# A fused audio tower: order of the weight preparation in the pipeline's fill

**Profiler page.** One profiled execution on the slowest core, in us unless ns is written; L12 is line 12 of the kernel. 1 busy time (PEld: TensorE's weight loads), 2 busy tenths in 40 slices (PEclk: granted clock), 3 DMA queues, 4 the chain that ended last, 5 costly groups with the idle time before them and its releaser, 6 DMA issues. The chain is left out here.

```text
span 1706.2 us, 38324 instructions
## 1 busy us (share of the span) xinstructions
PE 1511.4 (89%) x10468; PEld 853.7 (50%) x10468; DVE 1498.2 (88%) x3720; ACT 1338.5 (78%) x2605; POOL 1079.8 (63%) x1742
## 2 busy tenths in 40 slices
PE   1699999999999999999999999999984888888886
PEld 0244545555555555555555555455432666666664
DVE  5478999999999999999999999998845999999996
ACT  2358888888888888888888888888774888888885
POOL 2345666666666566666666666666434777777774
PEclk9999999999999999999999999999996999999998
DMA  3333433333333333343333333333201010101011
GB/s 118 123 102 105 111 90 102 107 99 103 106 94 88 103 105 101 101 112 87 101 102 94 101 104 110 88 101 104 84 3 37 28 36 27 36 27 36 27 36 37
DMA packets 115024, 139.69 MB, mean 82 GB/s; under 512 B 8581, under 2 KB 101349, under 8 KB 114466
## 3 DMA queue, kind: packets, MB, share of 16 engines
q1 hardware_dynamic: 113378, 134.43, 28.2%
q10 hardware_dynamic: 1600, 4.72, 0.7%
HBM read 68.81 MB, written 70.31 MB: 82 GB/s over the span
## 5 line engine op out<-in xcount | busy, mean ns | idle before, releaser
L665 DVE TENSOR_REDUCE maxima<-maxima_ps 125x1 f32<-125x375 f32 x1536 | 791.9, 542 | 56.3 <-PE maxima_ps L433 49.7
L510 ACT ACTIVATE probs<-scores_ps 125x750 f32<-125x750 f32 x768 | 595.4, 791 | 52.4 <-PE scores_ps L450 49.6
L433 PE MATMUL maxima_ps<-k_stack,q_stack 96*125 96x375 bf16 x1536 | 546.3, 360 | 41.1 <-DVE maxima L665 26.2
L433 PEld LDWEIGHTS maxima_ps<-k_stack,q_stack 96*125 96x125 bf16 x1536 | 206.9, 135 | 431.7 <-DVE maxima L665 297.5
L450 PE MATMUL scores_ps<-q_stack,k_stack 99*125 99x375 bf16 x1536 | 376.2, 326 | 1.8 <-ACT probs L510 1.1
L466 PE MATMUL heads_ps<-probs,values 125*32 125x375 f32 x3072 | 322.6, 492 | 0.4 <-ACT heads_sb L517 0.3
L450 PEld LDWEIGHTS scores_ps<-q_stack,k_stack 99*125 99x125 bf16 x1536 | 207.9, 138 | 33.2 <-ACT probs L510 9.1
L1162 PE MATMUL gate_up_ps<-f_gu,f_x_ints_t 128*125 128x512 bf16 x768 | 184.1, 383 | 22.4 <-DVE f_product L1274 21.5
L976 POOL TENSOR_TENSOR attn<-attn,w_vec 125x256 f32<-125x256 f32 x96 | 69.9, 728 | 156.2 <-ACT square_junk L559 156.2
L1218 ACT ACTIVATE f_silu<-gate_up_ps,f_gate_up_scale 125x512 f32<-125x512 f32 x192 | 131.9, 687 | 36.1 <-PE gate_up_ps L1162 29.1
L1274 DVE SCALAR_TENSOR_TENSOR f_product<-gate_up_ps,f_gate_up_scale,f_silu 125x512 f32<-125x512 f32 x192 | 137.0, 745 | 2.9 <-ACT f_silu L1218 0.8
(11 more groups left out here) (129 smaller groups left out, 2568.7 us busy)
## 6 DMA issues: line engine op xcount, KB each, us to landing
q_stack<-q_scratch SPq DMA_DIRECT2D x64, 562.5 KB, 4.6
q_scratch<-parts SPq DMA_DIRECT2D x64, 281.2 KB, 3.0
k_stack<-k_scratch SPq DMA_DIRECT2D x64, 281.2 KB, 5.1
q_scratch<-parts SPq DMA_DIRECT2D x64, 187.5 KB, 3.6
out<-f_result SPq DMA_DIRECT2D x32, 375.0 KB
k_scratch<-parts SPq DMA_DIRECT2D x32, 281.2 KB, 3.2
x_sb<-x SPq DMA_DIRECT2D x32, 187.5 KB, 4.6
k_scratch<-parts SPq DMA_DIRECT2D x32, 187.5 KB, 3.7
```

The source lines that it names most:

```text
L433: nc.tensor.matmul(maxima_ps[0:P, u % 2, 0:T], q_stack[parity][0:ROWS, head, tile_cols(t)], k_stack[parity][0:ROWS, head // 2, :], start=T ...
L510: nc.scalar.activation(probs[:, n % TILES, 2 * k:2 * k + 2, :], scores_ps[0:P, k, :, 0:T], ACT.Exp, scale=float(D) ** -0.5).then_inc(probs ...
L665: nc.vector.tensor_reduce(maxima[:, t, head:head + 1], maxima_ps[0:P, u % 2, 0:T], axis=AX.X, op=ALU.max)\
```

**Old kernel.**

- median of 3 runs: 1707.85 us
- lowest and highest: 1703.64 and 1708.68 us
- profiled execution, its own time: 1708.02 us
- its span: 1706.2 us
- mean granted TensorE clock: 0.985
- busy share: TensorE, VectorE, ScalarE, GpSimd: 89%, 88%, 78%, 63%
- longest groups: VectorE maxima, ScalarE exponentials, TensorE score maxima: 791.9, 595.4, 546.3 us

**Computes.**

```python
def weight_quant(w):
    scale = 1.0 / jnp.clip(jnp.mean(jnp.abs(w)), 1e-05, None)
    return jnp.clip(jnp.round(w * scale), -1, 1) / scale

def reference(x, tok_W, tok_b, wq, bq, wk, bk, wv, bv, wo, bo, ln_g, ln_b, w_gate, w_up, w_down):
    # embedding: xt is x with time first
    fwd = _ewma_scan(xt)
    bwd = _ewma_scan(xt[::-1])[::-1]
    h = jnp.einsum('btc,dc->btd', jnp.moveaxis((fwd + bwd) * 0.5, 0, 1), tok_W) + tok_b
    # attention: 16 query heads, 8 key heads of 16; bitlinear = rmsnorm, act_quant, weight_quant, product
    y = _layernorm(h)
    q, k, v = bitlinear(y, wq, bq), bitlinear(y, wk, bk), bitlinear(y, wv, bv)
    attn = jax.nn.softmax(sim(q, k) / 4, axis=-1)
    h = h + bitlinear(layernorm(attn @ v, ln_g, ln_b), wo, bo)
    # feed-forward, 256 to 1024 and back
    y = _layernorm(h)
    return h + _bitlinear(jax.nn.silu(_bitlinear(y, w_gate)) * _bitlinear(y, w_up), w_down)
```

**Modification.** The first batch's `x`, the embedding weight and the vectors are loaded ahead of the small weights, and the large weights are loaded only once the small ones have arrived. VectorE takes the small totals after the first batch's scans, and scales the small weights in step 7 of iteration -3, after the three embeddings of step 4 to 6. The magnitudes of the large weights are all summed on VectorE (two matrices ahead of iteration -2, one in its step 7), where before ScalarE took two of them in halves; the rounding of the large weights comes at the end of iteration -2, not at its start, and TensorE's matmul of the totals too. The rows of ones are filled by GpSimd at the end of iteration -1, not at the very start.

```diff
--- before.py
+++ after.py
@@ -135,7 +135,6 @@
         wo_f = rows(LATE - 6, 2).rearrange("p (h n) -> p h n", h=HALVES)
         ones = rows(LATE - 7, 1)[:, 0:128]
         sums = sb("sums", [128, 7], FP32)
-        half_sums = sb("half_sums", [128, 4], FP32)
         inverse = sb("inverse", [128, 7], FP32)
         source = {WQ: qkv_f[:, :, 0:E], WK: qkv_f[:, :, E:E + KV], WV: qkv_f[:, :, E + KV:E + 2 * KV], WO: wo_f[:, :, :],
                   WG: gu_f[:, :, 0:INNER], WU: gu_f[:, :, INNER:2 * INNER], WD: down_f[:, :, :]}
@@ -152,7 +151,6 @@
         small_total = sem("w_small_total")
         small_step = sem("w_small_step")
         small_set = sem("w_small_set")
-        big_halves = sem("w_big_halves")
         big_sums = sem("w_big_sums")
         big_total = sem("w_big_total")
         big_scaled = sem("w_big_scaled")
@@ -341,10 +339,10 @@
                 if isinstance(it, int) and it == -EMBED:
                     sp.dma_start(w.tokw[:, :], tokw_t).then_inc(vectors_loaded, 16)
                     sp.dma_start(w.vec[:, :], vectors.broadcast_to((P, vectors.shape[1]))).then_inc(vectors_loaded, 16)
+                    sp.dma_start(qkv_f, qkv_t.rearrange("(h p) n -> p h n", p=128)).then_inc(small_loaded, 16)
+                    sp.dma_start(wo_f, wo_t.rearrange("(h p) n -> p h n", p=128)).then_inc(small_loaded, 16)
                     sp.dma_start(w.qk_bias[:, :], qk_bias).then_inc(vectors_loaded, 16)
 
-            sp.dma_start(qkv_f, qkv_t.rearrange("(h p) n -> p h n", p=128)).then_inc(small_loaded, 16)
-            sp.dma_start(wo_f, wo_t.rearrange("(h p) n -> p h n", p=128)).then_inc(small_loaded, 16)
             run_iterations(sp, iteration)
 
         @block.tensor
@@ -476,8 +474,6 @@
                     nc.tensor.matmul(maxima_ps[:, 0, 0:4], ones, sums[:, 0:4], start=True, stop=True).then_inc(small_total, 1)
                     pe.wait_ge(vectors_loaded, 48)
                 if isinstance(it, int) and it == -PROJECT:
-                    pe.wait_ge(big_sums, 3)
-                    nc.tensor.matmul(maxima_ps[:, 1, 0:3], ones, sums[:, 4:7], start=True, stop=True).then_inc(big_total, 1)
                     pe.wait_ge(small_set, 1)
                 if isinstance(it, int) and it == -MAXIMA:
                     pe.wait_ge(big_scaled, 1)
@@ -500,6 +496,9 @@
                         weigh_values(STEPS - 1, it + OUTPUT, 1 - parity)
                     if live(it, MAXIMA):
                         score_for_maximum(n, 3, m, 1 - parity)
+                if isinstance(it, int) and it == -PROJECT:
+                    pe.wait_ge(big_sums, 3)
+                    nc.tensor.matmul(maxima_ps[:, 1, 0:3], ones, sums[:, 4:7], start=True, stop=True).then_inc(big_total, 1)
 
             run_iterations(pe, iteration)
 
@@ -610,22 +609,12 @@
                 if name and not name.startswith(("tok", "back", "wo")) and live(it, STAGE_OF[name]):
                     empty(name, it)
 
-            def total_halves(i, load):
-                act.wait_ge(big_loaded[load], 16)
-                for h in range(2):
-                    n = source[i].shape[1] // 2
-                    at = 2 * (i - WU) + h
-                    nc.scalar.activation(ternary[i][:, h * n:(h + 1) * n, :], source[i][:, h * n:(h + 1) * n, :], ACT.Abs,
-                                         accum_out=half_sums[:, at:at + 1]).then_inc(big_halves, 1)
-
             def make_ternary(i):
                 act.wait_ge(big_rounded, i - WG + 1)
                 nc.scalar.activation(ternary[i], source[i], ACT.Copy, bias=-MAGIC).then_inc(big_done, 1)
 
             def iteration(it, parity):
                 if isinstance(it, int) and it == -PROJECT:
-                    total_halves(WU, 0)
-                    total_halves(WD, 1)
                     act.wait_ge(small_set, 1)
                     act.wait_ge(vectors_loaded, 48)
                 if isinstance(it, int) and it == -MAXIMA:
@@ -645,6 +634,7 @@
                         exps(n, 1, it + SCORES)
                     do_extras(n, 1, it)
 
+            act.wait_ge(small_loaded, 32)
             act.dma_start(gu_f, gu_t.rearrange("(h p) n -> p h n", p=128)).then_inc(big_loaded[0], 16)
             act.dma_start(down_f, down_t.rearrange("(h p) n -> p h n", p=128)).then_inc(big_loaded[1], 16)
             run_iterations(act, iteration)
@@ -834,12 +824,9 @@
                 last.then_inc(small_set, 1)
                 dve.wait_ge(small_set, 1)
 
-            def total_big():
-                dve.wait_ge(big_loaded[0], 16)
-                total_of(WG, big_sums)
-                dve.wait_ge(big_halves, 4)
-                nc.vector.tensor_tensor(sums[:, WU:WD + 1], half_sums[:, 0:4:2], half_sums[:, 1:4:2], ALU.add)\
-                    .then_inc(big_sums, 2)
+            def total_big(i):
+                dve.wait_ge(big_loaded[1 if i == WD else 0], 16)
+                total_of(i, big_sums)
 
             def round_big():
                 dve.wait_ge(big_total, 1)
@@ -860,16 +847,19 @@
             def iteration(it, parity):
                 if isinstance(it, int) and it == -EMBED:
                     dve.wait_ge(constants_set, CONSTANTS)
-                    total_small()
                 if isinstance(it, int) and it == -PROJECT:
-                    total_big()
-                    round_big()
+                    total_big(WG)
+                    total_big(WU)
                 if isinstance(it, int) and it == 0:
                     dve.wait_ge(big_saved, 32)
                 for n in range(STEPS):
                     if isinstance(it, int) and it == -EMBED and n == 2:
+                        total_small()
+                        dve.wait_ge(vectors_loaded, 48)
+                    if isinstance(it, int) and it == -EMBED and n == 7:
                         scale_small()
-                        dve.wait_ge(vectors_loaded, 48)
+                    if isinstance(it, int) and it == -PROJECT and n == 7:
+                        total_big(WD)
                     slot(2 * n, it, parity)
                     for u in range(4):
                         if u == 2:
@@ -879,6 +869,8 @@
                         for work, which, stage in extras.get((n, u), ()):
                             if live(it, stage):
                                 work(1 - parity if work is head_factors else which, it + stage)
+                if isinstance(it, int) and it == -PROJECT:
+                    round_big()
 
             run_iterations(dve, iteration)
 
@@ -897,9 +889,6 @@
                 nc.gpsimd.affine_select(out=m[:, :], in_=m[:, :], compare_op=ALU.not_equal, fill=1.0, base=0,
                                         pattern=[[-1, 128]], channel_multiplier=1).then_inc(constants_set, 1)
             pool.wait_ge(constants_set, CONSTANTS)
-            for p in range(2):
-                nc.gpsimd.memset(k_stack[p][ROWS:SHIFT_ROWS, :, :], 1.0).then_inc(rows_of_ones, 1)
-            pool.wait_ge(rows_of_ones, 2)
 
             def scale_values(m, parity):
 
@@ -1040,6 +1029,12 @@
                     add_value_bias(m, 1 - parity)
                 if live(it, EMBED):
                     quantise_tokens(d)
+                if isinstance(it, int) and it == -MAXIMA:
+                    pool.wait_ge(h_quantised, EMBED - MAXIMA + 1)
+                    pool.wait_ge(v_ready, 1)
+                    for p in range(2):
+                        nc.gpsimd.memset(k_stack[p][ROWS:SHIFT_ROWS, :, :], 1.0).then_inc(rows_of_ones, 1)
+                    pool.wait_ge(rows_of_ones, 2)
 
             run_iterations(pool, iteration)
 
```

**Estimate beforehand.** VectorE (88% busy) and TensorE (89%) set the unchanged steady pace, so only the serial fill counts: the second scan's 13 us lead shrinks to 12.4, less 3.3 for the fill of ones, net 9.1 us; predicted 1699 us, range 1693 to 1704.

**Outcome.** The kernel needs nearly the same time, 0.28% less.

| | before | after |
|---|---|---|
| median (8 executions each) | 1706.82 us | 1701.79 us |
| lowest and highest | 1702.35 and 1708.93 us | 1698.90 and 1702.57 us |
| ratio, 95% interval | | 0.9972 (0.9960 to 0.9984) |
| profiled execution, its own time and span | 1708.02 and 1706.2 us | 1702.15 and 1700.3 us |

The account below looks back on a forecast made before the run.

Parts of the forecast that it names:

- The first embedding 9 us earlier, at 10.7 us: Start of the fill: from about 5.5 us, two scans (2.0 us), addition (1.0), small totals (1.9), then the first embedding matmul.
- The second batch's scan 13 us earlier: Fill on VectorE: starts at about 26.6 us, not 39.6, losing the rounding but keeping two large totals, 2 x 2.28 us.
- The rounding nearly hidden, 0.8 us for the last ternary copy and the emptying of the turned tokens: After the second batch's scan: 8 us of rounding from about 45.1 ends at 53.1; next projection loses about 0.8 us.
- its strongest danger: Rounding meets the maxima, ternary copies hold ScalarE 3 us more, fill of ones costs 5.1; some 4 us remain, 1704 us.
- 12.4 us: Lead left at the next projection, after the 0.8 us loss and before the wait for the rows of ones.
- The fill of ones gives 3.3 us back: Before the first scores: GpSimd's 5.1 us fill now follows the third quantisation, only 1.9 us ahead; TensorE waits 3.3 us.
- The forecast net at the first scores: End of the fill: 12.4 us of lead with 3.3 us given back for the rows of ones, net 9.1 us.

**Why the prediction was right in direction and range, and wrong in two terms.**

The time was forecast at 1699 us, from 1693 to 1704, 9.1 us below before; it came out at 1701.8, with 5.0 us saved, little more than half. The mechanism was right: the saving comes from taking preparation of weights out of the serial chain of the first two batches, the fill. That the time lies inside the range is partly luck. The traces show 3.7 us at the first scores, and 3.7 us below the 1707.85 us that the forecast started from would have been 1704.2, just outside. Before, the first embedding waited until 19.8 us for vectors queued behind the large weights, and 8 us of rounding stood ahead of the second batch's scan. With the loads' order changed alone the kernel took 1707.4 us, with the large weights' totals and rounding moved alone 1704.2, with both and the fill of ones left at the very start 1701.0, beside 1710.2 for the kernel before on the same chip: 2.8, 6.0 and 9.3 us saved. So the main cause is the move of the large weights' work, by which the second batch's scan no longer waits for their rounding; the loads' order is the smaller one, and the two add up within the intervals. What the loads' order saved alone is not explained by its trace, whose first scores came only 0.4 us earlier; beside the move of the large weights' work it brought them 2.5 us forward.

- **The first embedding 9 us earlier, at 10.7 us.** It started at 14.4 us, 5.4 us earlier. This is the first step that failed. The sum had scans, addition and totals behind the landing of the first batch (its terms give 10.4 us, not 10.7), but no term for the landing of the small weights, whose totals VectorE takes ahead of the embedding. They landed at 11.9 us, after 6.5 us of idle VectorE, while the first batch itself had landed at 3.4. With the vectors loaded to 128 and not 125 partitions the small weights landed at 10.1 us, so 1.8 of the missing 3.7 us are owed to how that one transfer is spread over the DMA engines. The rest is probably the size of the loads, which no run varied.
- **The second batch's scan 13 us earlier.** It was 9.8 us earlier, and all of the shortfall was handed down from the first step. The term itself, 8 us of rounding away and 4.5 us of totals kept, was right.
- **The rounding nearly hidden, 0.8 us for the last ternary copy and the emptying of the turned tokens.** This is the second step that failed: it cost 3.3 us, the fall of the lead from 9.9 us at the first maximum matmul to 6.6 at the next projection. The rounding ran from 47.7 to 57.5 us, 9.7 us and not 8; its clips took 1.51 to 1.91 us with GpSimd at work, 1.28 before with GpSimd idle. The three copies held ScalarE until 59.4, so that the turned tokens were emptied at 60.3. The forecast had this as its strongest danger, with 3 us for it. It also took 12.4 us as what is left of 13 less 0.8, which is 12.2. With the copies put behind the emptying the projection came 2.2 us earlier and the first scores 1.4 us; with the rounding left out (and the feed-forward weights not ternary), 3.9 and 3.5 us earlier.
- **The fill of ones gives 3.3 us back.** This was right: TensorE waited 3.4 us for it, and with the fill alone put back at the start the kernel took 1699.4 us against 1702.7 on the same chip.

The forecast net at the first scores was 9.1 us; the trace has 3.7 there and 3.4 in iteration 25, and the medians 5.0. The 1.6 us between are inside the measurement's interval (2.7 to 6.8 us). In the two profiled executions, which end 5.9 us apart, two moments of TensorE at its lower clock that only the one of before has are worth 1.3 us each, one near the end of the attention stage, at 1228 us, and one in the last matmuls; whether the change has a part in them is open. With all three places changed (fill at the start, copies later, vectors to 128 partitions) the kernel took 1696.5 us, 6.2 us below the kernel after on the same chip. The sum had booked 3.3 us as given back and missed 5.4 more at the first scores, 8.7 together, so most of it was recovered and not all.

**What to carry to other kernels.**

When a wait is removed at the head of a serial fill, write down every input that the next instruction in each engine's list still needs and when it lands, not only the one that ended the old wait: here the wait moved from one load to another, and 3.7 of the 9 us forecast for the first step went with it. Work moved "behind" a stage is hidden only if no later queue holds it in front of something needed; check the in-order list of each engine that takes part, here ScalarE's copies ahead of the emptying and GpSimd's fill ahead of the first scores. An operation without inputs, like filling a constant, belongs where its engine is idle anyway.

**What the runs showed of the hardware.**

- VectorE's fp32 clips and GpSimd's instructions, all on SBUF, take longer side by side. The clip of 128x2048 took 1.28 us beside an idle GpSimd (before) and 1.51, 1.61 and 1.91 us beside a working one (after), the same in all traces with the rounding at its new place; GpSimd's quantisation of three tiles took 2.35 us beside the rounding and 1.39 without it, its splitting step 1.48 and 0.53. Leaving the rounding out shows the effect on GpSimd; the effect on VectorE is read from the durations alone. The Trainium skill, "SBUF — State Buffer", section "SBUF: two separate sides", says that VectorE's two-port operations and GpSimd share one pair of ports, which one of them holds for a whole instruction; the durations agree with that.
- With the 562.5 KB of vectors loaded to 125 partitions, the DMA engines were busy for only 3 tenths of the last 3 us of the loads, and what was queued behind it landed at 11.9 us; with 128 partitions it landed at 10.1, 1.8 us earlier.
- The same pair of score matmuls takes 0.83 us early in the fill and 0.48 us later, a factor of 1.7, and the turn came at some time between 96 and 112 us in different executions, more than 7 us apart for one kernel. Both executions of the kernel after with the fill at the start have a granted clock of 0.50 beside the slow pairs and of 1.00 beside the fast ones, so these are TensorE's two levels, 1.2 and 2.4 GHz. In the kernels before and after, the profile gives 1.00 there in either case, and the level is inferred from the durations.
